# Making q, k and v of the first three batches in the scan stage, and those of the last batch inside attention

### What is the reference?

```python
x = x + _layernorm(selective_scan_layer(_layernorm(x)))       # 256 inner channels, 16 states
y = _layernorm(x)
r = _rmsnorm(y, ln1_w)
q, k, v = r @ wq.T, r @ wk.T, r @ wv.T                        # 16 heads of 8
probs = softmax(q k^T / sqrt(8))                              # 1024 x 1024 for each head and batch
h = y + (probs @ v) @ wo.T
h = h + moe(_rmsnorm(h, ln2_w))                               # top 2 of 8 experts
x = x + _layernorm(h)
```

### What does the change do?

Inside the scan block, `rmsnorm`, transpose, q, k and v of batch b are made in steps 9 to 15 of the scans of batch b + 1, and the split in parts runs on into the first steps of the scans after that (for batch 2: behind the last scan). v goes to a new DRAM tensor and is read back at the start of attention. The buffers of this take the room of one state slot (`STATES` 6 to 5). In attention the two layer norms and the rms norm of batch 3 are cut in 14 steps, placed in units 4, 6, 8 and 14 of quads 0 to 3; transposes, q, k and v follow in quads 4 to 7, by the same ring of PSUM slots as the pieces. The block of code ahead of the quads is gone but for the pieces.

```diff
-STATES = 6
+STATES = 5
 # scan_layer
+            12: (("delta", 1, 0), ("delta", 1, 1), ("rturn", 0), ("rturn", 1)),
+            13: (("q", 0), ("q", 1)),
+            14: (("k", 0), ("k", 1)),
+            15: (("v", 0), ("v", 1)),
+        GATE, NORM_Y, NORM_F, NORM_R, SPLIT, DELTA = 0, 4, 7, 9, 11, (13, 14)
+        SUBTRACT = {14: (0, 0), 15: (0, 1), 0: (1, 2), 1: (1, 3)}
+        MIDDLE = {15: (0, 0), 0: (1, 1), 1: (1, 2), 2: (1, 3)}
+        LOWEST = {0: (1, 0), 1: (1, 1), 3: (1, 2), 4: (1, 3)}
+        def norm_x(b):
+            return 10 if b < 0 else 0
 # sync
+                for b in range(B - 1):
+                    for c in range(NB):
+                        sp.wait_ge(bank_used, emptied_by(b + 1, KS) + c + 1)
+                        sp.dma_start(io["scratch_v"][b, :, half(c)], v_out[:, c, :]).then_inc(v_stored, 16)
+                    for p in range(2 * NB):
+                        t, c = p // NB, p % NB
+                        sp.wait_ge(parts_ready, b * 2 * NB + p + 1)
+                        for x in range(3):
+                            sp.dma_start(io["scratch"][b * PER:(b + 1) * PER, t, x, :, half(c)], parts[:, p, x, :]).then_inc(parts_stored, 16)
+                sp.wait_ge(v_stored, 16 * NB * (B - 1))
+                sp.wait_ge(parts_stored, 16 * 3 * 2 * NB * (B - 1))
 # gpsimd
+                    if before and n == NORM_R + 2:
+                        root()
+                        nc.gpsimd.tensor_tensor(cen[:], xf[:, prev * QT:(prev + 1) * QT, :], bc(rstd, QT), ALU.mult).then_inc(r_ready, 1)
...
+                    for of, p in split_piece(SUBTRACT, n, b):
+                        pool.wait_ge(bank_used, emptied_piece(of, p))
+                        nc.gpsimd.tensor_tensor(rest[:, p, :], rest[:, p, :], parts[:, p, 0, :], ALU.subtract).then_inc(rest_ready, 1)
+                    for of, p in split_piece(LOWEST, n, b):
+                        pool.wait_ge(part2_ready, of * 2 * NB + p + 1)
+                        nc.gpsimd.tensor_tensor(parts[:, p, 2, :], rest[:, p, :], parts[:, p, 1, :], ALU.subtract).then_inc(parts_ready, 1)
 # scalar
+                    elif what in ("q", "k"):
+                        p = ("q", "k").index(what) * NB + at[0]
+                        if b:
+                            act.wait_ge(parts_stored, b * 2 * NB * 48)
+                        if b + 2 < B:
+                            act.wait_ge(delta_ready, (b + 2) * NH2 + p // NB + 1)
+                        nc.scalar.activation(rest[:, p, :], bank, ACT.Copy)
+                        last = nc.scalar.activation(parts[:, p, 0, :], bank, ACT.Copy)
...
+                for product_n in products(NS - 1, B - 1, True, False):
+                    empty(*product_n)
                 for product_n in products(OUT, B, True, False):
                     empty(*product_n)
+                for n in range(3):
+                    middle_parts(n, B)
 # attention
-        EARLY = (0, 0, 0, 16)
+        NORMS = {(k // 4, (4, 6, 8, 14)[k % 4]): k for k in range(14)}
+        TURNS = {(4, 4): 0, (4, 8): 1}
+        SPLITS = {(5, 4): 0, (5, 8): 1, (6, 4): 2, (6, 8): 3}
+        VALUES = {(7, 4): 0, (7, 8): 1}
 # sync
-                for b in range(B):
-                    for t in range(2):
-                        sp.wait_ge(parts_ready, b * 2 + t + 1)
-                        for x in range(3):
-                            sp.dma_start(scratch[b * PER:(b + 1) * PER, t, x], parts[t][:, x, :]).then_inc(parts_out[t], 16)
-                    if b < 2:
-                        load_stacks(b)
+                load_stacks(0)
+                for b in range(B - 1):
+                    sp.dma_start(v_all[:, b * QT:(b + 1) * QT, :].rearrange("p q d -> p (q d)"), io["scratch_v"][b]).then_inc(v_in, 16)
+                load_stacks(1)
 # tensor
-                for b in range(B):
-                    transposed(b)
...
-                    project(b)
                 pe.wait_ge(stack_in, STACKED)
-                for n in range(sum(EARLY), NMAX):
+                for n in range(NMAX):
                     piece(0, n)
 # vector, in unit(i, u)
+                    if (i, u) in NORMS:
+                        norm_step(NORMS[i, u])
+                    if (i, u) in TURNS:
+                        turned(TURNS[i, u])
+                    if (i, u) in SPLITS:
+                        split(SPLITS[i, u])
+                    if (i, u) in VALUES:
+                        values_kept(VALUES[i, u])
```

More of the change, by code:

```diff
@@ L80, in build @@
         ln2w = sb("ln2w", [P, 1])
+        w_q = sb("w_q", [P, DIM])
+        w_k = sb("w_k", [P, DIM])
+        w_v = sb("w_v", [P, DIM])
         def bc(stat, n):
             return stat[:, 0:n].unsqueeze(2).broadcast_to([P, n, DIM])
[L86 to L94, removed]
         def pool_rstd(pool, k, n, var_ready, rstd_ready):
@@ L111, in build @@
         attn = sb("attn", [P, B, QT, DIM])
-        attention(nc, sem, io, xs, xf, ident, rstd, xn, ln1w, cen, attn, bc, centred, variance, pool_rstd, expert_load, expert_loads)
+        attention(nc, sem, io, xs, xf, ident, ssum, ssum2, rstd, xn, ln1w, cen, sqr, w_q, w_k, w_v, attn, bc, pool_rstd, expert_load, expert_loads)
         rT = sb("rT", [P, B, L])
@@ L155, in scan_layer @@
         state = sb("state", [P, STATES, L])
+        rmsT = sqr[:].rearrange("p q d -> p (q d)")
+        rest = soft[:].rearrange("p h (c t) -> p (h c) t", t=HB)
+        parts = sb("parts", [P, 2 * NB, 3, HB], BF16)
         cbc = sb("cbc", [P, 2, L])
         osb = conv_w[:].rearrange("p m k -> p (m k)").rearrange("p (q d) -> p q d", d=DIM)
+        v_out = osb[:].rearrange("p (c q) d -> p c (q d)", c=NB)
         psB = pb("psB", [P, L])
@@ L195, in scan_layer @@
         xf_ready = sem("a_xf_ready")
+        r_ready = sem("a_r_ready")
+        rest_ready = sem("a_rest_ready")
+        part2_ready = sem("a_part2_ready")
+        parts_ready = sem("a_parts_ready")
+        parts_stored = sem("a_parts_stored")
+        v_stored = sem("a_v_stored")
         x_rows = io["x"].rearrange("b (q p) d -> p (b q) d", p=P)
@@ L228, in scan_layer, with split_piece @@
             11: (("delta", 0, 0), ("delta", 0, 1)),
-            12: (("delta", 1, 0), ("delta", 1, 1)),
-        }
+            12: (("delta", 1, 0), ("delta", 1, 1), ("rturn", 0), ("rturn", 1)),
+            13: (("q", 0), ("q", 1)),
+            14: (("k", 0), ("k", 1)),
+            15: (("v", 0), ("v", 1)),
+        }
+        OF_BEFORE = ("out", "rturn", "q", "k", "v")
+        RTURN, QS, KS = 12, 13, 14
         AHEAD, TURN, OUT, ROWS = 1, 0, 2, 10
-        FILLED = sum(len(v) for n, v in PRODUCTS.items() if n != OUT)
         FIRST = [psC[:, 0], psC[:, 1], psB[:, 0:HB], psB[:, HB:L]]
         SILU_AT, SOFT_AT = 8, (11, 12)
-        GATE, NORM_Y, NORM_F, NORM_X, SPLIT, DELTA = 0, 4, 7, 10, 11, (13, 14)
+        GATE, NORM_Y, NORM_F, NORM_R, SPLIT, DELTA = 0, 4, 7, 9, 11, (13, 14)
[4 more added lines that the diff above has]
+            return 10 if b < 0 else 0
+        def split_piece(table, n, b):
+            if n in table:
+                back, p = table[n]
+                if 0 <= b - 1 - back < B - 1:
+                    yield b - 1 - back, p
         def products(n, b, before, after):
             for what, *at in PRODUCTS.get(n, ()):
-                batch = b - 1 if what == "out" else b + 1
-                if (before if what == "out" else after):
-                    yield what, batch, at
+                of_before = what in OF_BEFORE
+                if (before if of_before else after):
+                    yield what, b - 1 if of_before else b + 1, at
         def emptied_by(scan, n):
@@ L250, in emptied_by, with emptied_piece @@
                        for b in range(-1, scan + 1) for m in PRODUCTS if b < scan or m <= n)
+        FILLED = sum(len(list(products(n, -1, False, True))) for n in PRODUCTS)
+        def emptied_piece(b, p):
+            return emptied_by(b + 1, RTURN) + p + 1
         def half(c):
@@ L261, in _ @@
                     sp.dma_start(xs[:, QT:, :], x_rows[:, QT:, :]).then_inc(x_load, 16)
+                    for dst, src in late_loads:
+                        sp.dma_start(dst, src).then_inc(x_load, 16)
                 sp.wait_ge(load, LOADED)
-                sp.wait_ge(x_load, 16)
+                sp.wait_ge(x_load, X_LOADED)
+                for b in range(B - 1):
[9 more added lines that the diff above has]
+                sp.wait_ge(parts_stored, 16 * 3 * 2 * NB * (B - 1))
             @block.gpsimd
@@ L290, in other_work @@
                     prev, nxt, later = b - 1, b + 1, b + 2
-                    if later < B and n == NORM_X + 2:
+                    if later < B and n == norm_x(b) + 2:
                         root()
@@ L380, in product @@
                         last = nc.tensor.matmul(bank, dt_w[:, h * P:(h + 1) * P], dtin[:, half(c)], start=True, stop=True)
+                    elif what == "rturn":
+                        pe.wait_ge(r_ready, b + 1)
```

(147 more changed lines are left out.)

132 lines of the change are left out of this document (35 added, 97 removed).

### What did one profiled run look like?

The page is one execution under the profiler, slowest core; times in us unless marked ns, Lnnn a source line. Parts: engine busy times, 40 slices in busy tenths (PEclk is TensorE's granted clock), DMA queues, the critical chain, the costliest instruction groups (busy, mean ns, idle before and its releaser), DMA issues. The chain is left out here.

```text
span 1978.8 us, 20123 instructions
## 1 busy us (share of the span) xinstructions
PE 1685.4 (85%) x7425; PEld 707.6 (36%) x7504; DVE 1512.1 (76%) x2307; ACT 950.1 (48%) x1121; POOL 462.7 (23%) x239
## 2 busy tenths in 40 slices
PE   4697787687676634899999999999999979999998
PEld 2232332232232321133333333333333265666665
DVE  1889999999999654888888888888888045555555
ACT  3656346446434122166666666666666722222221
POOL 1555556655666433300000000000000010000000
PEclk9798998998998865599999999999999969999999
DMA  2000000000000022241111111111100000000000
GB/s 62 1 0 0 0 0 0 1 0 0 1 0 0 4 88 58 60 99 30 29 25 25 26 25 25 25 26 25 25 1 2 1 0 1 6 6 6 6 11 11
DMA packets 28689, 35.44 MB, mean 18 GB/s; under 512 B 6824, under 2 KB 14768, under 8 KB 28592
## 3 DMA queue, kind: packets, MB, share of 16 engines
q1 hardware_dynamic: 28592, 34.17, 8.1%
HBM read 25.37 MB, written 8.39 MB: 17 GB/s over the span
## 5 line engine op out<-in xcount | busy, mean ns | idle before, releaser
L1064 DVE TENSOR_REDUCE mpiece<-banks 128x1 f32<-128x512 f32 x1024 | 642.1, 683 | 90.5 <-PE banks L880 84.4
L1004 ACT ACTIVATE probs<-psS 128x1024 f32<-128x1024 f32 x512 | 496.2, 1021 | 275.0 <-PE psS L896 258.6
L880 PE MATMUL banks<-k_stack,q_stack 96*128 96x512 bf16 x1024 | 371.7, 401 | 25.8 <-DVE mpiece L1064 25.1
L326 POOL TENSOR_TENSOR state<-state,cbc 128x1024 f32<-128x1024 f32 x128 | 307.4, 2403 | 231.1 <-DVE state L644 230.4
L896 PE MATMUL psS<-q_stack,k_stack 128*128 128x512 bf16 x945 | 288.5, 381 | 5.0 <-ACT probs L1004 0.8
L414 PE MATMUL psY<-state,ident 128*128 128x512 f32 x512 | 276.3, 623 | 1.5 <-POOL state L326 1.5
L906 PE MATMUL banks<-probs,vq 128*32 128x512 f32 x2048 | 274.0, 606 | 0.0
L401 PE MATMUL psB<-stack,sel 96*128 96x512 bf16 x256 | 105.7, 414 | 153.6 <-DVE state L644 148.4
L880 PEld LDWEIGHTS banks<-k_stack,q_stack 96*128 96x128 bf16 x1024 | 81.5, 97 | 332.7 <-DVE mpiece L1064 269.8
L1361 ACT ACTIVATE gate<-psA 128x512 f32<-128x512 f32 x128 | 76.4, 597 | 256.0 <-PE psU L1333 256.0
L636 DVE TENSOR_TENSOR psB<-du,psB 128x512 f32<-128x512 f32 x256 | 173.2, 677 | 17.6 <-PE psB L401 17.5
(11 more groups left out here) (177 smaller groups left out, 1515.7 us busy)
## 6 DMA issues: line engine op xcount, KB each, us to landing
q_stack<-scratch SPq DMA_DIRECT2D x144, 64.0 KB
k_stack<-scratch SPq DMA_DIRECT2D x144, 64.0 KB
scratch<-probs SPq DMA_DIRECT2D x24, 256.0 KB
out<-xs SPq DMA_DIRECT2D x8, 256.0 KB, 2.3
w<-in_w1T SPq DMA_DIRECT2D x1, 1024.0 KB, 13.2
w<-in_w3T SPq DMA_DIRECT2D x1, 1024.0 KB, 15.9
q_stack<-m_parts SPq DMA_DIRECT2D x48, 8.0 KB, 1.8
xs<-in_x SPq DMA_DIRECT2D x1, 512.0 KB
```

The costliest lines, as they stand in the source:

```text
L326: nc.gpsimd.tensor_tensor(state[:, j % STATES, :], state[:, j % STATES, :], cbc[:, n % 2, :], ALU.mult).then_inc(hc_ready, 1)
L880: nc.tensor.matmul(next_slot(), q_stack[0:KM, s, h, q * P:(q + 1) * P], k_stack[0:KM, s, h, half * HB:(half + 1) * HB], start=True, stop=T ...
L1004: nc.scalar.activation(probs[:, u % 2, pair, :], psS[:, pair, :], ACT.Exp, scale=SCALE).then_inc(exp_done, 1)
L1064: nc.vector.reduce_max(mpiece[:, i % 2, n:n + 1], next_slot(), AX).then_inc(slot_emptied, 1)
```

### How long did it take before?

| | before |
|---|---|
| time, median of 3 runs | 1974.51 us (1973.04 to 1977.19) |
| the profiled execution, its own time | 1980.6 us |
| its span | 1978.8 us |
| TensorE matmul busy | 1685.4 us (85%) |
| VectorE busy | 1512.1 us (76%) |
| ScalarE busy | 950.1 us (48%) |
| GpSimd busy | 462.7 us (23%) |
| mean granted TensorE clock | 0.929 |

### What was predicted before the run?

Scans were taken as VectorE bound, units as TensorE bound, with a 158 us serial chain between. Gap gain 60 less 10 (scans) and 12 (units) gave 38 us less, 1936 us, with 1908 to 1962 us for 8 in 10.

### Faster or slower?

The kernel now needs 1.4% less time.

| | before | changed |
|---|---|---|
| time, median of 4 runs each | 1975.85 us (1973.04 to 1978.48) | 1946.76 us (1945.95 to 1949.88) |
| ratio to before, 95% interval | | 0.9856 [0.9837, 0.9875] |
| span of the profiled execution | 1978.8 us | 1944.0 us |
| mean granted TensorE clock | 0.929 | 0.930 |

The account below looks back on a forecast made before the run.

Parts of the forecast that it names:

- The gap: Between the scan block's last output copy and attention's first exponential: 158 us falls to 98, a gain of 60.
- Parts, stores and the end of the scan block: Start of the new gap: batch 2's last parts wait behind ScalarE's last output copy, their stores must land, about 15 us.
- memsets and loads: In the new gap: clearing the ring slot and 18 loads, each issued in somewhat under 1 us, 25 us.
- the 64 pieces: In the new gap, ahead of the maxima: 64 pieces at 0.683 us, bound by VectorE, 44 us.
- a serial chain of norms, projections, splits and stores: Between last output copy and first exponential: 158 us in which no attention unit runs; the change removes the chain.
- The scans: Scan block, bound by VectorE, busy 277.3 of 300 us: 10 us given back in all.
- three mean squares: In the scans, added to VectorE: a reduction of this size took 1.22 us, some 4.5 us in all.
- new waits: In the scans: eight GpSimd subtractions per batch, ten ScalarE copies, one state slot less; 6 us allowed.
- The units: Attention units, bound by TensorE, busy 437.4 of 440 us: 12 us given back in all.
- TensorE's own work on batch 3: In the units: 8 transposes, 4 float32 projections and the v products, about 6 us directly on the bound.
- stalls by VectorE's steps: In the units: about 26 us of VectorE steps, mostly in its free tenth and the slots' slack, 6 us of stall.
- The way to end slower: Engines wait mutually at scan steps 12 to 15, norm steps stall TensorE 21 us: about 2007 us; slower 0.05.

### Why was the prediction right, and where its sizes were off?

The kernel got faster, from 1975.85 to 1946.76 us, ratio 0.9856 [0.9837, 0.9875]. The main cause is the gap between the scans and the attention units, where the norms, projections and splits of four batches ran in turn: it shrank from 158.0 to 92.3 us in the two profiles. It is the move of batches 0 to 2 into the scans that bought this: with that half alone, batch 3 put back ahead of the units, the kernel took 1948.31 us, ratio 0.9869 [0.9852, 0.9885], as good as the whole.

**The gap: forecast 158 to 98 us, measured 92.3.** Parts, stores and the end of the scan block took 17.6 us (forecast 15), memsets and loads 22.7 (forecast 25), the 64 pieces 38.4 (forecast 44) and the leg from the maxima to the first exponential 13.6 (forecast 14). The pieces were mis-sized: 0.683 us is the length of one reduction, but they follow each other at 0.60 us, as their ends overlap; a count times a mean length over-states a dense stretch. The end of the scan block waits for the last parts and their stores: in a kernel that leaves the rms norm, q, k, v, split and stores of batches 1 and 2 out, attention's first memset followed the last copy by 0.9 us instead of 17.6.

**The forecast called the gap a serial chain of norms, projections, splits and stores: right in the main, and the stores were the smaller part.** With the stores of batches 1 to 3 taken out of the kernel before, ScalarE waited 50.6 us less for stores, but the gap fell by only 18.2 us, from 158.0 to 139.8. The largest wait in a list was mostly a cover over engines that were busy or waiting beneath it.

**The scans: forecast 10 us given back (4.5 for three mean squares, 6 for new waits), measured 18.7.** This is the step that missed. The start of VectorE's scans against before, batch by batch, gives the account of the last scan's 19.1 us: 0.9 at the block's start, which varied from -0.5 to +0.9 us between runs of the same code; 3.7 in batch 0, where nothing of q, k or v is made; 7.4 for three mean squares; 5.7 for waits at steps 13 and 14 of batches 1 and 2; 1.4 left over, not explained. The mean squares were mis-sized, a moved norm was missed, and the waits came near their 6 us:

- The forecast allowed 1.5 us for a mean square (its reduction took 1.2). It measured 2.47 us each, because the scaling of eight numbers per partition behind the reduction took 1.31 us there and not 0.17. In the timeline before the change:

```profile
167.77 2.34 POOL L326 TENSOR_TENSOR state<-state,cbc 128x1024 f32<-128x1024 f32 x1 [1.32 <-DVE state L644]
168.84 1.30 DVE L580 TENSOR_SCALAR ssum<-ssum 128x8 f32<-128x8 f32 x1
```

  and in that of the changed kernel:

```profile
226.73 0.17 DVE L673 TENSOR_SCALAR ssum<-ssum 128x8 f32<-128x8 f32 x1
```

  The first of these scalings ends at 170.14 us, 0.03 behind GpSimd's multiplication of states. In the changed kernel 18 of the 19 such scalings between the first and the last scan start inside a multiplication and end 0.03 us behind it; the one at 226.73 us has none beside it. The Trainium skill, SBUF — State Buffer, section "SBUF: two separate sides", says that GpSimd and some instructions of VectorE share a port pair as an exclusive lock: whichever starts first has it for its whole instruction, and the other waits. The trace agrees by these ends; no run changed GpSimd alone to show it.
- The layer norm of batch 2's x moved from step 10 to step 0. With that one line put back, batch 0's scans lost 3.9 us, all that they had grown by. At step 10 the norm had covered 1.65 us of TensorE's lateness and kept the casts behind it out of GpSimd's multiplication of states (1.40 us for two, against 3.43). The forecast had not priced this move. The total of that single run, 1945.88 us, does not show the gain: stretches that the edit does not touch took 4.6 us more.
- The waits at steps 13 and 14 are VectorE's, for TensorE. TensorE had the transposes of the new work in its order ahead of the next step's broadcast, and they waited for ScalarE to empty the two PSUM banks of the delta products. In the timeline of the changed kernel:

```profile
350.58 0.68 ACT L558 ACTIVATE delta<-psC,dt_b 128x512 f32<-128x512 f32 x1
...
351.31 0.65 PE L440 MATMUL psC<-ident,cen 128*128 128x128 f32 x4 [0.50 <-ACT delta L558]
...
352.47 0.66 PE L440 MATMUL psC<-ident,cen 128*128 128x128 f32 x4 [0.50 <-ACT delta L558]
...
353.38 0.69 DVE L741 TENSOR_TENSOR psB<-du,psB 128x512 f32<-128x512 f32 x1 [2.85 <-PE psB L471]
```

  and VectorE's same multiplication before the change:

```profile
343.22 0.69 DVE L636 TENSOR_TENSOR psB<-du,psB 128x512 f32<-128x512 f32 x1 [0.66 <-PE psB L401]
```

  The Trainium skill, PSUM — Partial Sum Buffer, section "Engine vs sequencer instructions", says that matmuls start and complete in program order. By that, the broadcast can't pass the transposes; here VectorE stood 2.85 us, where it stood 0.66 before. With batches 1 and 2 left out of this work and the state slots as few, the growth of the scans of batches 2 and 3 went from 8.5 to 0.5 us, so it is the new work and not the lost state slot. Transposes at another step were not tried. ScalarE's new copies, which the forecast counted as ten a batch, are sixteen.

**The units: forecast 12 us given back, measured 13.8.** The forecast had 6 us for TensorE's own work on batch 3 and 6 for stalls by VectorE's steps. Quads 4 to 7, with the transposes, projections and splits, grew by 6.4 us in all, quads 0 to 3, with the norm steps, by 7.4. With twelve of the norm steps taken out of the units, these took 7.2 us less. The way to end slower that the forecast named, 20 us of waits in each of three batches and 1.5 us for each norm step, did not come: the waits were 5.7 us in all and a norm step cost 0.6.

**What the forecast did not separate.** It summed both halves of the change. Against the kernel with batch 3 ahead of the units, the second half, batch 3 inside them, gave 17.5 us in the gap and cost 15.4 in the units: nothing that the totals of 1946.76 and 1948.31 us resolve. Its norm steps left a stretch where VectorE stood idle 46.7 us for the stacks of the first quad, for one where it is idle 0.35 of every 2.84 us. With 12 of the 14 steps put into that idle stretch, the kernel took 1941.58 us, ratio 0.9823 [0.9809, 0.9837].

**The sum.** By the profiles it is 66 - 19 - 14 + 2 = 35 us against a forecast of 38, and by the medians 29. The profiled execution of the kernel before was nearly 5 us above its median, and no run shows which stage holds that. The sum by the profiles came so near in part by luck: the gap gave 5.7 us more than forecast, and the scans took back 8.7 more.

### What carries over to other kernels?

Before work is moved out of a serial stretch, split the stretch by what would remain without it: work that runs beside a wait that stays is free there, and costs when it goes to a stage that is nearly full. A long wait for one thing, here 66.4 us for stores, was far more than its removal gave, 18.2; look at what runs beneath it. A step moved along a busy engine can cost time though its work stays the same, here 3.9 us, since it may have been filling a neighbour's lateness.

### What did the runs show of the hardware that was not expected?

- A VectorE scaling of 128x8 numbers took 1.31 us in the scans, where GpSimd multiplies, and 0.17 us where GpSimd stood idle; two casts of 32x1024 took 3.43 us where the first started inside such a multiplication, and 1.40 beside a GpSimd instruction on 128x8 numbers.
- VectorE reductions of 128x512 with a mean length of 0.68 us followed each other at 0.60 us.
- The same loads of 18 stacks took from 15.4 us (718.0 to the first piece at 733.4) to 17.7 us (694.4 to 712.1) in different kernels, with no edit to them.
